# Mixer-and-FFN kernel on one Trainium2 core: every fourth gate slot's third block to ScalarE and GpSimd, with a reordered hand-over between the stages

**Profile.** The page is one execution under the profiler, slowest core; times in us unless marked ns, Lnnn a source line. Parts: engine busy times, 40 slices in busy tenths (PEclk is TensorE's granted clock), DMA queues, the critical chain, the costliest instruction groups (busy, mean ns, idle before and its releaser), DMA issues.

```text
span 2715.7 us, 41604 instructions
## 1 busy us (share of the span) xinstructions
PE 2636.8 (97%) x14964; PEld 1527.8 (56%) x14964; DVE 2390.1 (88%) x2881; ACT 1576.4 (58%) x2658; POOL 2004.1 (74%) x961
## 2 busy tenths in 40 slices
PE   8999999899999999999999999989999998999999
PEld 4555554355555555555555555556666665565644
DVE  7888978599999998888888888899999999999920
ACT  4444646666666677777777777655555555445400
POOL 2311233388989998889898889888999898999811
PEclk9999999899999999999999999989999999999999
DMA  7755486355565545454544445665555658666531
GB/s 258 239 174 194 156 279 206 140 165 177 162 192 159 171 132 154 141 160 127 164 132 143 144 140 156 187 194 129 152 147 135 166 130 257 174 181 183 160 117 59
DMA packets 335245, 450.40 MB, mean 166 GB/s; under 512 B 166592, under 2 KB 177088, under 8 KB 330944
## 3 DMA queue, kind: packets, MB, share of 16 engines
q1 hardware_dynamic: 335040, 447.74, 55.7%
HBM read 312.92 MB, written 134.74 MB: 165 GB/s over the span
## 4 chain that ended last, share of the span: by engine, by line
PE 38%; DVE 29%; issue 10%; POOL 3%; DMA 1%; ACT 0%; DVEq 0%; SPq 0%; POOLq 0%; ACTq 0%
DVE inj L1599 15%; DVE ysum L1619 9%; PE main_bank L1850 7%; PE main_bank L1852 7%; PE xtp_turned L1807 7%; PE main_bank L1928 4%; PE misc_bank L1852 4%; PE misc_bank L1850 4%; PE misc_bank L1928 2%; POOL inj L1752 2%; DMA gs_s<-work 1%; DVE work L1642 1%; PE main_bank L1863 1%; DVE us L1628 1%; DVE ysum L1611 1%
## 5 line engine op out<-in xcount | busy, mean ns | idle before, releaser
L1752 POOL TENSOR_TENSOR inj<-dd,bb 128x2048 f32<-128x2048 f32 x255 | 1157.6, 4540 | 212.5 <-PE xtp_turned L1807 180.4
L1807 PE MATMUL xtp_turned<-ident,inj 128*128 128x128 f32 x4096 | 626.4, 276 | 48.5 <-DVE inj L1599 35.6
L1599 DVE TENSOR_TENSOR_SCAN inj<-ssm_decay,carry,inj 128x512 f32<-128x512 f32 x512 | 651.9, 1273 | 2.0 <-ACT ssm_decay L1441 1.5
L1807 PEld LDWEIGHTS xtp_turned<-ident,inj 128*128 128x128 f32 x4096 | 504.7, 142 | 260.8 <-DVE inj L1599 83.3
L1599 DVE TENSOR_TENSOR_SCAN inj<-main_decay,carry,inj 128x512 f32<-128x512 f32 x512 | 648.5, 1267 | 0.1
L1619 DVE SCALAR_TENSOR_TENSOR ysum<-xtp_turned,cT,ysum 128x512 f32<-128x512 f32 x707 | 517.3, 732 | 96.4 <-PE xtp_turned L1807 95.6
L1441 ACT ACTIVATE main_decay<-dd,aneg 128x512 f32<-128x512 f32 x511 | 351.4, 688 | 393.3 <-DVE inj L1599 393.2
L1441 ACT ACTIVATE ssm_decay<-dd,aneg 128x512 f32<-128x512 f32 x511 | 352.5, 690 | 304.3 <-DVE inj L1599 303.0
L1850 PE MATMUL main_bank<-xx,work 128*128 128x512 f16 x936 | 354.8, 379 | 0.2 <-ACT work L1454 0.2
L1852 PE MATMUL main_bank<-xx,work 128*128 128x512 f16 x936 | 354.7, 379 | 0.0
L1765 POOL TENSOR_TENSOR ysum<-ysum,work 128x512 f32<-128x512 f32 x239 | 305.4, 1278 | 10.5 <-ACT work L1487 10.5
(11 more groups left out here) (245 smaller groups left out, 3954.6 us busy)
## 6 DMA issues: line engine op xcount, KB each, us to landing
bb<-bt_s SPq DMA_DIRECT2D x128, 512.0 KB, 5.9
work<-w_s SPq DMA_DIRECT2D x48, 512.0 KB, 3.9
work<-in_gu_q SPq DMA_DIRECT2D x88, 256.0 KB, 3.4
u_s<-inj SPq DMA_DIRECT2D x64, 256.0 KB, 4.5
dd<-dt_s SPq DMA_DIRECT2D x32, 512.0 KB, 7.5
gs_s<-work SPq DMA_DIRECT2D x63, 256.0 KB, 6.3
us<-u_s SPq DMA_DIRECT2D x60, 256.0 KB, 5.6
gs<-gs_s SPq DMA_DIRECT2D x60, 256.0 KB, 6.4
```

The source lines that it names most:

```text
L1599: v.tensor_tensor_scan(inj[:, s % RING, j, :], decay[j % 2][:, :], inj[:, s % RING, j, :], carry[:, step % G * J + j, n:n + 1], ALU.mult, ...
L1752: pool.tensor_tensor(inj[:, e % RING, :, :], dub[:, step % 2, :, :], bb[:, e % (2 * B_PAIRS):e % (2 * B_PAIRS) + 1, :].broadcast_to([P, J, ...
L1807: mm = pe.transpose(turned[t % 2][:, j * P:(j + 1) * P], inj[:, s % RING, j, t * P:(t + 1) * P], ident[:, :])
```

**Timings so far.**

| | us |
|---|---|
| median of 3 runs (lowest, highest) | 2716.29 (2712.78, 2721.24) |
| the profiled execution, its own time | 2717.45 |
| its span in the trace | 2715.7 |
| last gate product of the first stage ends; first scan starts | 513.07; 513.79 |
| gate slots 2 to 60 | 538.94 to 974.0 |
| feed-forward slots | 974 to about 1780 |

**Reference program.**

```python
proj = xn @ W_in.T;  u, gate = proj[:, :2048], proj[:, 2048:]
u  = silu(causal_conv4(u) + conv_b)
ts, B, C = split(u @ W_x.T, (64, 16, 16));  each rms-normalised
dt = softplus(ts @ W_dt.T + b_dt);  A = -exp(A_log)
state[t] = state[t-1] * exp(dt[t] * A) + dt[t] * u[t] * B[t]      # 2048 channels x 16 states
y  = (sum_n state[:, n] * C[n] + u * D) * silu(gate)
s  = y @ W_out.T
g  = silu(ffn(xn))     # gate/up/down of width 2752, integer weights, rank-32 additions
out = x + s * g
```

**Patch.** Five things, in one diff:

1. `third(s)` also holds for s in 0 to 59 with s % 4 == 1: 15 slots, 1, 5, ..., 57.
2. In the first stage's last chunk, tiles w = 2, 6, 10, 14 (`by_vector`) get their magnitude (negative form) from VectorE; `dt_sum` becomes one instruction of 512 columns for each tile, five tiles behind; the last logarithm is split in two pairs (`log_pair`); the decays of the first scans come at w = 14; ScalarE loads the table set for exp and tanh at the end of the stage.
3. The fourth gate product (`EARLY - 1`, 24 matmuls) moves from the end of the first stage to the head of slot 0.
4. SyncE: gates 0 and 1 are stored in its slot 0, gates 2 and 3, which have buffers of their own, count on a semaphore of their own (`z_se`), `gate(4)` and all later wait for one store less, and `load_bb` comes behind the gate stores, in even slots.
5. ScalarE scales `gsc` in slot 2 and not ahead of the loop; `weigh_third` drops two waits.

```diff
-                    for m in range(2 * DT, 6 * HK):
+                    for m in range(2 * DT, 5 * HK):
                         between(m)
...
-                return DOWN0 <= s < DOWN0 + 4 * TT - 8 and s % 4 == 1
+                return (0 <= s < FF0 or DOWN0 <= s < DOWN0 + 4 * TT - 8) and s % 4 == 1
...
-                        if s % 2 == 1 or s == 0:
-                            pair = (s + 7) // 2
-                            if pair < STEPS * N // 2:
-                                sp.wait_ge(s_inj, LEAD + 2 * pair - 4)
-                                load_bb(pair)
...
-                        for u in gates_in(s - 1) if s else ():
+                        if s == 1:
+                            for u in (2, 3):
+                                sp.wait_ge(z_g, LEAD + u + 1)
+                                sp.dma_start(gs_s[0, u, :, 0, :], gate_to(u)).then_inc(z_se, 16)
+                        for u in gates_in(s - 1) if s > 1 else ():
...
+                        if s == 0:
+                            for u in range(2):
+                                sp.wait_ge(z_g, LEAD + u + 1)
+                                sp.dma_start(gs_s[0, u, :, 0, :], gate_to(u)).then_inc(z_st[u], 16)
+                        pair = (s + 6) // 2
+                        if s % 2 == 0 and pair < STEPS * N // 2:
+                            sp.wait_ge(s_inj, LEAD + 2 * pair - 4)
+                            load_bb(pair)
...
                         if u >= EARLY:
-                            v.wait_ge(z_st[u % 2], LEAD + u // 2 * 16)
+                            v.wait_ge(z_st[u % 2], LEAD + (u // 2 - 1) * 16)
...
+                            if s == 0 and u == 0:
+                                gate_product(EARLY - 1, 0, HK)
                             if s < FF0:
                                 gate_product(s + EARLY, 2 * u, 2 * u + 2)
...
-                    act.wait_ge(s_const, LEAD + 32)
-                    for m in range(2):
-                        act.activation(gsc[:, m, :], gsc[:, m, :], ACT.Copy, scale=Q_STEP * G_SCALE
-                                       ).then_inc(s_gsc, 1)
-
                     for s in range(SLOTS):
...
+                        if s == 2:
+                            act.wait_ge(s_const, LEAD + 32)
+                            for m in range(2):
+                                act.activation(gsc[:, m, :], gsc[:, m, :], ACT.Copy, scale=Q_STEP * G_SCALE
+                                               ).then_inc(s_gsc, 1)
...
                     for w in range(DT):
                         positive(w)
+                        if by_vector(w):
+                            last_negative(w)
                         if w in (6, 13):
                             low_low(2 if w == 6 else 3)
-                        if w in (6, 10, 14):
-                            dt_sum((w - 6) // 4)
-                    dt_sum(G - 1)
+                        if w >= 5:
+                            dt_sum(w - 5)
+                    for w in range(DT - 5, DT):
+                        dt_sum(w)
...
+                        if w == DT - 1:
+                            log_pair(DT - 4)
+                    log_pair(DT - 2)
+                    act.preload_act_table_set("exp_and_others")
```

More of the change, by code:

```diff
@@ L287, in misc_free @@
                     else:
-                        eng.wait_ge(f_nab, LEAD + c * DT + r - 1)
+                        magnitudes(eng, c * DT + r - 1)
             LAST = DT * C
@@ L585, in _ @@
                     for w in range(DT + 1):
-                        if w < DT:
+                        if w < DT and not by_vector(w):
                             size(w)
```

96 lines of the change are left out of this document (66 added, 30 removed).

**Effect.** Faster: a run takes 0.84% less time than it did.

| | us |
|---|---|
| changed kernel, median of 4 runs (lowest, highest) | 2693.25 (2691.17, 2698.02) |
| kernel before, median of 4 runs | 2716.89 (2712.78, 2721.24) |
| ratio of the two, 95% interval | 0.9916 (0.9902 to 0.9930) |
| the profiled execution of the changed kernel, its own time; its span | 2698.02; 2696.2 |

A forecast was written before the change was run, and what follows sets the result against it. VectorE was taken to set the pace in the gate slots, TensorE in the feed-forward slots. The terms, 9.7 + 5.4 + 6.8 + 1.9 = 23.8 us, gave a forecast of 2692.5 us, range 2685 to 2704.

The forecast's parts named there:

- Term 1: Gate slots: 15 third blocks leave VectorE for ScalarE and GpSimd, gaining 9.7 us; bounds 0 and 9.7.
- Term 2: End of the first stage: the barrier comes 5.4 us earlier; bounds 3.4 and 7.4.
- Term 3: Slots 0 and 1: slot 2 is reached 6.8 us sooner after the memset; bounds 5.3 and 8.5.
- Term 4: Gate slots after slot 2: `gate` no longer waits for stores, gaining 1.9 us; bounds 0 and 1.9.
- The moved `load_bb` costs nothing: SyncE's queue: the load waits for the same `inj`, goes at most one slot later, rows needed three slots after.
- GpSimd's queue turns the sign: Gate slots: the third addition's wait for `weigh_third` holds up each `inj`; at 4.3 us, 2725; chance 0.02.
- The last rival: Some other wait keeps slot s+1 at full length and the load order brings store waits back; 2704, chance 0.03.
- What would show it: List of signs: first scan near 508.4, slot 2 at 17 to 19 us, no gate idle over 1 us.
- GpSimd eating term 1: Gate slots: GpSimd's four slots stretch to the old 30.18 us; gain 14.1, time 2702.2; chance 0.14.
- the hand-over giving half: Barrier and slot 0: the hand-over gains 6.2 us in place of 12.2; time 2698.5; chance 0.14.
- both together: Gate slots and hand-over: both larger rivals occur at once; time 2708; chance 0.03.

The follow-up runs named there:

- no_third: The changed kernel without part 1, so no third block in the 15 gate slots; 2702.80 us.
- two_thirds: The changed kernel with the third block in every second gate slot, 30 in place of 15; 2697.34 us.
- third_only: The kernel before with part 1 alone and the changed waits of `weigh_third`; 2742.27 us.
- third_bb: third_only with one thing more, `load_bb` behind the gate stores of even slots; 2701.29 us.
- old_dt: The changed kernel with the last chunk's dt chain (magnitudes, logarithms, sums, decays) as in the kernel before; 2695.25 us.
- gate3_back: The changed kernel with the whole fourth gate product back ahead of the barrier, behind the new dt chain; 2694.13 us.
- no_preload: The changed kernel without the table load ahead of the barrier, so that it falls behind it; 2694.66 us.
- split_more: gate3_split with a third block in four more slots of step 0 and the wait of two_thirds; 2689.24 us.
- low_first: The changed kernel with `low_high(3)` on ScalarE ahead of the size of tile 12, not behind it; 2693.62 us.
- gate3_split: The changed kernel with the fourth gate product halved, 12 matmuls ahead of the barrier and 12 behind; 2690.78 us.

**Why the prediction was right, point by point.**

**The sum** was 23.8 us; the medians give 23.6, the stages of the profiles 22.3. That the medians agree to 0.2 us is in part luck. Term by term the profiles are off by more, some up and some down: term 1 by 1.0 too much, terms 2 and 3 together by 1.6 too much (12.2 forecast, 10.6 measured), term 4 by 1.0 too little.

**Term 1, the third block: 9.7 forecast, 8.7 measured** (no_third against changed), inside the bounds. In the four slots above the short one is shorter by the 0.65 us of the forecast. Of the 1.0 us that is missing 0.7 is idle time of VectorE (423.44 less 422.74; none in no_third), 0.5 of it one wait for a decay; the rest lies in its busy time, where the instructions that stay became slightly longer: `add_up` 740 ns for 730 in no_third, `gate` 670 for 659. The parts that were laid out held: GpSimd's four slots (28.77 us, 28.67 forecast) and ScalarE's room. Only the addition with its wait was longer, 1.2 + 1.27 = 2.5 us for the 2.0 laid out.

The Trainium skill, GPSIMD Engine Reference, section "Engine selection", puts an elementwise addition on VectorE and calls GpSimd some two times slower on two inputs, which speaks against the move. The trace agrees that the addition is slower there: 1273 ns for 740, 1.7 times. But the engine that had room was GpSimd, and the kernel gained 8.7 us; two_thirds shows where the move stops paying, which is where GpSimd is full (30 thirds gain 4.3 us, 15 gain 8.7).

**Term 4, the store waits: 1.9 forecast, 2.9 measured** (before against no_third). The gate waits were 1.9 to 2.0; the other 0.9 is in VectorE's busy time, 433.06 before and 432.12 in no_third.

**The step that failed** stands in the working of term 4: "The moved `load_bb` costs nothing". That sentence asked what the move might cost, and nowhere was it asked what the third block would cost without it. In the gate slots the order of SyncE's queue was priced at 1.9 us. With the third block there it is worth 41 us (third_only against third_bb), 35.6 of them in the gates. Term 1 counted how far the addition delays `inj` and who among the engines waits for that, and left out the one DMA that waits for `inj`, with the gate stores behind it. The number came out right because the change had both parts. The rival in which GpSimd's queue turns the sign looked at the right engine and the wrong follower: in third_only the addition with its wait is 38.3/15 + 1.27 = 3.8 us in the mean, past the 3.7 from which that rival had the whole gain gone, yet VectorE waits 34.2 us for stores and its scans 0.3 in all. So with SyncE's old order that rival's sign is what comes, by another way. The last rival named "the load order" in passing, at 2704.

**Term 2, the barrier: 5.4 forecast.** In the executions whose chain ran at full clock it is 43.31 - 38.99 = 4.3; in the changed kernel's own profile, with the low clock in the chain, 2.2, below the lower bound of 3.4. The missing 1.1: the last positive part comes 31.84 us after the `bt_s` store where 31.0 was laid out, since `low_low(3)`, two small sums, a positive part and a magnitude stand ahead of it on VectorE with no idle time between, more than the forecast's 501.2 allowed, and from there to the memset it is 7.14 where 6.9 was. By parts, the 4.3 us are 1.7 ahead of the last positive part (33.50 before, 31.84), 0.8 for the small steps behind it and 1.9 for the fourth product out of the way (9.81 before, 7.94 in old_dt, 7.14). That the new chain takes the low clock at 488 out of TensorE's row came as forecast (old_dt). Moving the fourth product, which I named as what ends last, is worth little by itself, since slot 0 pays for it: with it back (gate3_back) chain and s01 take 56.62 us, and the changed order at full clock in both would take 38.99 + 17.04 = 56.03.

Of the table switch, 1.28 us is what its row shows. In the changed kernel it starts 0.01 us behind the logarithm's end, in no_preload the next activation starts 0.02 behind its own end, and the barrier is 7.14 us from the last positive part with and without it. The Trainium skill, ScalarE: Activation LUTs, section "What ACT_TABLE_LOAD costs", counts a drain of some 1.38 us beside it; these rows don't agree with that.

**Term 3, slots 0 and 1: 6.8 forecast.** Where TensorE ran at 1.2 GHz at the head of slot 0 (no_third) s01 was 18.63, 6.8 less than before; in the changed kernel's profile, at full clock, 8.4, the upper bound of 8.5. The slot's parts are as laid out: stores issued 2.5 us behind the memset, the first turn's weighing at 10.9 (10.8 forecast), 16.95 forecast for slot 2 at full clock and 17.04 measured. But the early stores and the smaller counts of `gate`, to which the working gave the 7.71 us, were not needed: third_bb has neither and no such wait, and its s01 of 18.61 is as short as no_third's.

**What would show it**, as listed there: first scan at 514.83, late by the 3.3 us of the first stage and by 3 more of the chain; slot 2 at 17.04 us; no gate idle; 6.6 and 7.3 us slots; GpSimd 96% and VectorE over 99% busy. No gate idles at all, in slots 0 and 1 either. GpSimd eating term 1, the hand-over giving half and both together did not occur.

**What to carry to other kernels.**

A DMA queue is an engine of the pipeline too: before work is put ahead of an instruction, follow that instruction's semaphore into the queue of every engine, and ask what stands behind the DMA that waits for it. A wait that costs nothing (274 us of it here) can become the dearest thing in the kernel when its releaser comes some us later; put the DMA with the late releaser behind those that are ready, and judge by when the queue is released, not by how long it stands. And when a change has a part that seems only tidy, price the other parts without it.

**What the runs showed of the hardware that was not expected.**

The low TensorE clock that term 3 subtracts came in all seven profiles of kernels that leave TensorE the gap at the barrier, but not always there. In the changed kernel's it lies in the chain, from 472 to some 479, behind an idle stretch of TensorE of 1.96 us that ended at 471.43, and slot 0 ran at 1.00; in no_third's, whose first stage runs the same instructions, TensorE idled 0.69 us at that place, and the low clock lies in slot 0, behind the idle 2.56 us at the barrier. But idle time at that place alone does not settle it: split_more had 1.36 us there and no low clock, low_first 1.12 us and a short one. The windows view of the changed kernel and of no_third, in that order:

```profile
471.00:472.00 1.00, 0.57 (x5) 0.56 (x6) 0.51 (x3) 0.48 (x1) 0.41 (x1) 1.00 0.00 0
472.00:473.00 1.00, 0.79 (x5) 0.24 (x3) 0.25 (x1) 0.77 (x2) 1.00 (x2) 0.55 0.00 0
...
474.00:478.00 4.00, 4.00 (x9) 0.76 (x7) 1.66 (x3) 0.69 (x1) 4.00 (x1) 0.50 0.24 74
...
514.52:518.52 4.00, 4.00 (x19) 1.78 (x19) 3.96 (x6) 2.30 (x4) 3.64 (x1) 1.00 0.96 305
```

```profile
504.75:508.75 4.00, 4.00 (x12) 1.47 (x12) 3.96 (x6) 2.30 (x4) 3.65 (x1) 0.60 0.93 302
```

It costs 1.6 us in slot 0 (18.63 for 17.04; term 3 subtracted 1.7) and 2.1 in the chain (41.08 for 38.99). The three kernels with the new chain and matmuls right ahead of the barrier (gate3_back, gate3_split, split_more) show no low clock from 466 us to slot 2 in their one profile each. old_dt has it in slot 0 and, as the kernel before, at 488. That filling the gap does away with it is what these profiles look like, and no more than that.

GpSimd's instructions became longer the fuller its time was: at 89, 96 and 99% busy `inj` took 4535 ns before, 4552 in the changed kernel and 4594 in two_thirds, and its additions 1280, 1284 and 1322. With 59 `inj` and 83 additions the lengthening makes 7 us of two_thirds' 422 busy ones against the kernel before (59 x 0.059 + 83 x 0.042). VectorE was nearly always busy in the first two and in no_third (4539 ns at 90%), so its load alone does not explain it. The cause was not tried.
